# Biases in the casts, and idle matrix products, in the three context attentions of a decoder

**Profile.** The page is one execution under the profiler, slowest core; times in us unless marked ns, Lnnn a source line. Parts: engine busy times, 40 slices in busy tenths (PEclk is TensorE's granted clock), DMA queues, the critical chain, the costliest instruction groups (busy, mean ns, idle before and its releaser), DMA issues. The chain is left out here.

```text
span 1484.1 us, 20703 instructions
## 1 busy us (share of the span) xinstructions
PE 1205.3 (81%) x7934; PEld 671.3 (45%) x7953; DVE 908.7 (61%) x1695; ACT 520.4 (35%) x827; POOL 191.6 (13%) x129
## 2 busy tenths in 40 slices
PE   5798997874555555889899982798999798998997
PEld 4344664321111111523367752345666444665664
DVE  3476567278998998355442258684456753564445
ACT  1254222362332332134343332463226643332322
POOL 0100000204665665100000001000000020000000
PEclk9599998887999999789999995799999999999999
DMA  1620112011433442340011000800110000000111
GB/s 56 128 44 18 36 39 73 5 60 71 141 141 123 141 145 87 90 88 2 1 51 42 31 8 11 160 2 28 38 40 21 32 23 2 1 2 6 38 38 31
DMA packets 61335, 77.72 MB, mean 52 GB/s; under 512 B 6371, under 2 KB 50029, under 8 KB 61110
## 3 DMA queue, kind: packets, MB, share of 16 engines
q1 hardware_dynamic: 61238, 76.40, 17.9%
HBM read 66.16 MB, written 10.22 MB: 51 GB/s over the span
## 5 line engine op out<-in xcount | busy, mean ns | idle before, releaser
L2418 PE MATMUL ps<-mb_hc,ident 128*128 128x512 f32 x256 | 127.0, 618 | 108.6 <-DVE mb_hc L2551 108.6
L2338 POOL TENSOR_TENSOR mb_dbu<-mb_du,mb_b_row 128x1024 f32<-128x1024 f32 x64 | 150.5, 2352 | 165.6 <-DVE ps L2545 88.2
L1180 DVE TENSOR_REDUCE sa_mx<-ps 128x4 f32<-128x1024 f32 x96 | 116.6, 1223 | 65.0 <-PE ps L994 64.4
L2545 DVE TENSOR_TENSOR_SCAN ps<-ps,mb_dbu 128x1024 f32<-128x1024 f32 x64 | 147.1, 2299 | 12.7 <-ACT ps L2483 2.6
L1433 DVE TENSOR_TENSOR ff_hid<-ff_gate,ps 128x512 f32<-128x512 f32 x104 | 71.4, 688 | 115.4 <-PE ps L1382 98.5
L1112 ACT ACTIVATE sa_probs<-ps 128x1024 f32<-128x1024 f32 x96 | 98.4, 1025 | 102.1 <-PE ps L1029 102.1
L2483 ACT ACTIVATE ps<-mb_delta,mb_a 128x1020 f32<-128x1020 f32 x64 | 71.4, 1115 | 168.4 <-DVE ps L2545 160.0
L2418 PEld LDWEIGHTS ps<-mb_hc,ident 128*128 128x128 f32 x256 | 43.4, 189 | 192.2 <-DVE mb_hc L2551 161.6
L1420 ACT ACTIVATE ff_gate<-ps 128x512 f32<-128x512 f32 x104 | 62.0, 598 | 193.3 <-PE ps L1378 193.3
L1394 PEld LDWEIGHTS ps<-ff_ring,ff_hid 128*128 128x128 f32 x832 | 100.6, 192 | 23.5 <-issue 23.5
L1378 PE MATMUL ps<-x_feat,ff_ring 128*128 128x512 f32 x208 | 108.5, 604 | 0.0
(11 more groups left out here) (343 smaller groups left out, 1893.8 us busy)
## 6 DMA issues: line engine op xcount, KB each, us to landing
mb_b_row<-L1a_bc SPq DMA_DIRECT2D x32, 512.0 KB, 4.4
mb_c_row<-L1a_bc SPq DMA_DIRECT2D x32, 512.0 KB, 3.6
ne_ring<-in_L1f_mats SPq DMA_DIRECT2D x8, 512.0 KB, 3.6
ff_ring<-in_L0f_units SPq DMA_DIRECT2D x18, 192.0 KB, 2.4
ff_ring<-in_L3f_units SPq DMA_DIRECT2D x18, 192.0 KB, 2.3
ff_ring<-in_L2f_units SPq DMA_DIRECT2D x16, 192.0 KB, 2.3
sa_rows<-L0x_copies SPq DMA_DIRECT2D x12, 192.0 KB, 4.3
sa_rows<-L1x_copies SPq DMA_DIRECT2D x12, 192.0 KB, 4.1
```

What stands on the lines that cost most here:

```text
L1180: dve.tensor_reduce(mx[:, u % 2, 2 * p:2 * p + 2, :].rearrange("p a t -> p (a t)"), ps[:, 2 * p:2 * p + 2, :].rearrange("p a (t k) -> p (a ...
L2338: pool.tensor_tensor(dbu[:, h, :], du[:, r, h, :], b_row[:, u, :], ALU.mult)\
L2418: last = pe.matmul(ps[:, 4 + 2 * h + n, :], core.ident[:, :], hc[:, h, n * HALF:(n + 1) * HALF], start=False, stop=k // 2 % N == N - 1)
L2545: dve.tensor_tensor_scan(way(HS, r), way(DA, r), way(dbu[:, h, :], r), 0.0, ALU.mult, ALU.add)\
```

**Timings so far.**

- profiled execution, its own time: 1485.98 us
- its span in the profile: 1484.1 us
- granted TensorE clock, mean of the span: 0.921
- TensorE busy: 1205.3 us, 81%
- VectorE busy: 908.7 us, 61%
- ScalarE busy: 520.4 us, 35%
- layer 0's context attention, about: 38 to 170 us of the span
- layer 1's: 606 to 743 us
- layer 2's: 920 to 1040 us

**Computes.**

```python
Q = query @ Wq.T + bq
K = key @ Wk.T + bk
V = value @ Wv.T + bv
...
scores = jnp.einsum('bhqd,bhkd->bhqk', Q, K) / jnp.sqrt(jnp.float32(DK))
scores = jnp.where(mask == 0, -jnp.inf, scores)
weights = jax.nn.softmax(scores, axis=-1)
attn = jnp.einsum('bhqk,bhkd->bhqd', weights, V)
attn = attn.transpose(0, 2, 1, 3).reshape(b, -1, D)
return attn @ Wo.T + bo
```

**Change tried.** The one-row products of the biases are gone, and every cast of queries and keys, of all three parts, adds the bias from a column of one value per partition instead (an activation on ScalarE, a `tensor_scalar` on VectorE). Layer 2's attention has no biases and keeps its plain casts. In all three stages TensorE gets 24 idle products of 128 x 128 x 128 in bf16 behind the waits for casts and constants and ahead of the first scores, and 8, 12 and 6 more in the tail.

```diff
-        self.rows = sb("rows", [1, 2, P])
+        self.bias = sb("bias", [P, 2])
...
                 def project(side, c):
...
-                    n = cols.stop - cols.start
-                    if biased:
-                        pe.matmul(rest(side, c), held.rows[0:1, side, :], core.ident[0:1, 0:1].to_broadcast([1, n]),
-                                  start=True, stop=False, skip_group_check=True)
                     if side == Q:
                         entry.features(pe, c // 2)
                     pe.matmul(rest(side, c), (wq_s, wk_s)[side], (core.x_feat, core.c_feat)[side][:, cols],
-                              start=not biased, stop=False, skip_group_check=True)\
+                              start=True, stop=False, skip_group_check=True)\
                       .then_inc(rest_ready[side][c].sem, 1)
...
                     pe.wait_ge(*part_cast[Q][2 + c](3))
                     pe.wait_ge(*part_cast[K][1 + c](3))
 
+                def keep_busy(products):
+                    for _ in range(products):
+                        pe.matmul(ps[:, PS_SC, 0:P], core.ident16[:, :], core.ident16[:, :], start=True, stop=True)
+
+                keep_busy(24)
+
                 def max_scores(u, p):
...
                 mix(UNITS - 1, 0)
                 mix(UNITS - 1, 1)
+                keep_busy(8)
+                pe.wait_ge(*sig["mixed_taken"](B))
+                keep_busy(12)
                 for t in range(TPB):
+                    if t:
+                        keep_busy(6)
                     pe.wait_ge(*sig["mixed_normed"](B + t))
                     output(2 + t, 6 + t, 7 + t)
...
                 def cast(side, c, part):
                     act.wait_ge(*rest_ready[side][c](part + 1))
-                    act.copy(parts[:, side, part, CHUNKS[side][c]], rest(side, c)).then_inc(part_cast[side][c].sem, 1)
+                    dst = parts[:, side, part, CHUNKS[side][c]]
+                    if biased:
+                        ins = act.activation(dst, rest(side, c), ACT.Identity, bias=held.bias[:, side:side + 1])
+                    else:
+                        ins = act.copy(dst, rest(side, c))
+                    ins.then_inc(part_cast[side][c].sem, 1)
+
+                act.wait_ge(*held.loaded(held_count))
...
                 def cast(side, c, part):
                     dve.wait_ge(*rest_ready[side][c](part + 1))
-                    dve.tensor_copy(parts[:, side, part, CHUNKS[side][c]], rest(side, c))\
-                       .then_inc(part_cast[side][c].sem, 1)
+                    dst = parts[:, side, part, CHUNKS[side][c]]
+                    if biased:
+                        ins = dve.tensor_scalar(dst, rest(side, c), held.bias[:, side:side + 1], None, ALU.add)
+                    else:
+                        ins = dve.tensor_copy(dst, rest(side, c))
+                    ins.then_inc(part_cast[side][c].sem, 1)
 
                 entry.on_vector(dve)
+                dve.wait_ge(*held.loaded(held_count))
```

More of the change, by code:

```diff
@@ L769, in loads @@
         found = [(self.mats[:, :, :], w["mats"])]
-        if "rows" in w:
-            found += [(self.rows[:, :, :], w["rows"]), (self.bv[:, :], w["bv"]),
+        if "bias" in w:
+            found += [(self.bias[:, :], w["bias"]), (self.bv[:, :], w["bv"]),
                       (self.bo[:, :], w["bo"].partition_broadcast(P))]
@@ L2586, in layout @@
     for s in ("L0", "L1"):
-        d[s + "x_rows"] = np.stack([a[s + "_xattn_bq"], a[s + "_xattn_bk"]])[None]
+        d[s + "x_bias"] = np.stack([a[s + "_xattn_bq"], a[s + "_xattn_bk"]], axis=1)
         d[s + "x_bv"], d[s + "x_bo"] = a[s + "_xattn_bv"][BY_LANE].reshape(P, 1), a[s + "_xattn_bo"]
```

**Forecast.** The prediction took one chain through TensorE, then VectorE's constants, to bound the biased stages ahead of the first scores. Its terms, 15.1 - 3 + 3 + 4 = 19 us, less a little for later rows, gave 1473 us, between 1463 and 1483.

**After the run.** The kernel now needs 1.3% less time.

The changed kernel took 1469.95 us (median of 4 runs, 1466.90 to 1471.85) beside 1489.78 us of the kernel before: a ratio of 0.9872 with a 95% interval of 0.9843 to 0.9902, which is faster by 1.3%. The profiled executions have spans of 1484.1 us before and 1465.0 us after, 19.1 us apart, and the two timelines divide these 19.1 us as follows. A stage's head runs from its first projection or bias product to TensorE's first product of scores that reads the rows; its rest runs from there to the first product of the next stage. In the timeline before, layer 0's stage ends by this at 144.62 us and layer 2's at 1016.65, earlier than the rounded times of the table on the profile before (170 and 1040).

The account below looks back on a forecast made before the run.

Parts of the forecast that it names:

- The main cause: In the biased stages, products of one row keep TensorE's clock low, and it recovers without them; no separate size.
- The work taken out: Ahead of the first scores in each biased stage, removing five one-row products shortens TensorE's chain by 5.75 us.
- From the first query projection to the first score: In the biased stages, layer 0 gains up to 7.1 us and layer 1 8, each charged 1.5 for idle products.
- The earlier key projections: Key casts stand ahead of the norm's root on ScalarE; earlier key projections give about 1.5 us per biased stage.
- A clock that stays up into the first scores: At the first scores of all three stages, a clock that stays up gives about 1 to 2 us each.
- The idle products of the tail cost nothing: In the tails of the stages, the idle products lie in waits and cost nothing.
- layer 2's head: Ahead of layer 2's first scores, the 24 idle products fit into 3.88 us of waiting for rows.
- The rival way: Rows' DMAs end the waits, clock stays low; 24 products delay first scores 2.5 us per stage: 1498 us; slower, chance 0.03.

**Why the prediction was right in its sum, and wrong in some of its terms.**

**The main cause, predicted and shown.** The prediction read from the stage without biases that the products of one row keep TensorE's clock low, and that it recovers without them. That is the main cause of the 19.8 us: with as many bias products at the same places in the kernel before, but over 128 rows in place of one, it took 1468.28 us, a ratio of 0.9863 (0.9839 to 0.9887) to the kernel before, where the change as a whole gave 0.9872. The granted clock over layer 0's query projections is 0.50 with one row and 0.88 with 128. It is not that a product of one row is slow in itself: at the full clock one of 256 columns took 0.67 us in its two passes, and so did one of 128 rows. Nor did TensorE lack work: in the kernel before it was busy 14.91 of 15.70 us there and stayed at 1.2 GHz. Layer 0's first key products show the fall itself, in the timeline of the kernel before:

```profile
38.79 0.67 PE L913 MATMUL ps<-ident,held_rows 1*128 1x256 f32 x2 [1.63 <-PEq L1692]
39.39 0.70 PE L917 MATMUL ps<-c_feat,held_mats 128*128 128x256 f32 x2
40.02 1.93 PE L913 MATMUL ps<-ident,held_rows 1*128 1x512 f32 x2
41.87 2.08 PE L917 MATMUL ps<-c_feat,held_mats 128*128 128x512 f32 x2
```

Behind the same wait of 1.63 us the changed kernel stayed at the full clock; here it dropped with TensorE at work without a break. The changed kernel started there 1.9 us earlier, but the start does not decide it: of four kernels that started there within 0.4 us of each other, only the two with products of one row dropped.

| kernel, first 5.0 us of layer 0's stage | from, us | TensorE busy, us | granted clock |
|---|---|---|---|
| before | 38.80 | 5.00 | 0.64 |
| before, with the idle products | 38.50 | 4.96 | 0.64 |
| before, bias products of 128 rows | 38.50 | 4.81 | 1.00 |
| biases in the casts, no idle products | 38.50 | 3.53 | 1.00 |

The products of one row are not the only thing that brings the clock down: in layer 1 of the changed kernel, which has none, it was 0.50 from 601.5 to 608.3 us, and then 0.94 to 612.2. With them it was 0.50 for 15.70 us of query projections and on into the scores. The Trainium skill's page "TensorE: Matmul & The Clock Gate", in its section "Part 1: The HAM clock gate", says that the gate is set by how busy the engine has been recently and that activity releases the throttle. Layer 2's projections agree with that (a clock of 1.00 over 6.00 us, before the change); the stretch of 15.70 us with products of one row does not, if busy is read as in the trace, and there the measurement decides.

**The work taken out (5.75 us per stage, at the low clock).** Right as an account of the old timeline, but not how the gain came: with the clock up, a product costs 0.43 us. A stage's head (from its first projection or bias product to its first product of scores) took 29.44 us in layer 0 and 30.76 in layer 1 before. Moving the biases without idle products left heads of 17.80 and 21.21 us, the products of 128 rows heads of 20.67 and 22.92. By these single traces the work, net of the longer casts, is worth 2.9 + 1.7 = 4.6 us over both stages, of the 21.2 us that the heads gained in all (29.44 + 30.76 - 17.80 - 21.21). It is an estimate: layer 1's head differed by 1.9 us between two traces of one kernel (24.06 and 22.19).

**From the first query projection to the first score (7.1 and 8 us, less 1.5 each for idle products).** Layer 0 went from 16.6 to 9.8 us (44.88 to 54.65), a net gain of 6.9 where 5.6 was forecast: the idle products were charged there but lay in the wait for rows. Layer 1 went from 19.1 to 15.1 us (601.48 to 616.56), a net gain of 4.1 where 6.5 was forecast. The 8 us itself was nearly right: with the biases moved and no idle products it took 11.7 us, 7.4 less than before. What was mis-sized is the charge for the idle products: layer 1 lost 1.0 to 3.2 us to them, where 1.5 was charged, as its head took 22.19 to 24.06 us in three traces with the 24 products and 20.88 and 21.21 in two without.

**The earlier key projections (1.5 us in each stage): a term that was mis-sized.** From the stage's start to the first query projection layer 0 went from 12.8 to 8.0 us, 4.8 gained, because the clock had fallen inside the key products there: with bias products of 128 rows, which add as much work, this part took 9.45 us, so about 3.4 of the 4.8 us are the clock and 1.5 the work. Layer 1 gained 2.3 (10.7 to 8.4).

**A clock that stays up into the first scores (1 to 2 us in each of three stages, 4 in the sum): the step that failed, in layers 0 and 2.** From the first score to the next stage, layers 0, 1 and 2 gained -0.10, 1.71 and 0.09 us. Layer 1's lies within the forecast, and there the time goes with the clock: at a granted clock of 0.87 over the first 30 us from the first score it took 106.27 us (before), at 0.98 104.56 (changed), and over all eight traces from 107.22 at 0.85 to 104.27 at 1.00. The idle products are not needed for most of it: without them it took 105.10 at 0.94. In layers 0 and 2 the clock over the same 30 us rose only from 0.78 to 0.83 and from 0.74 to 0.77, and the time did not follow: in layer 0 it is 76.23 to 76.70 us in all eight traces, at clocks of 0.76 to 0.83. In the kernel before with the idle products alone there was no gain in all, 1490.94 us, a ratio of 1.0018 (1.0001 to 1.0036). The timeline of the changed kernel shows in layer 0 how the clock is lost: between the first scores TensorE waits for VectorE's maxima and shifts, 1.18, 1.16 and 0.51 us, and the same four products that still take 0.39 us at 58.21 take 0.61 from 59.11 on.

```profile
56.43 0.39 PE L996 MATMUL ps<-sa_rows 48*128 48x256 bf16 x4 [1.18 <-DVE sa_mx L1199]
57.98 0.30 PE L1009 MATMUL ps<-ident,sa_shift 128*72 128x128 bf16 x2 [1.16 <-DVE sa_shift L1214]
58.21 0.39 PE L996 MATMUL ps<-sa_rows 48*128 48x256 bf16 x4
59.11 0.61 PE L996 MATMUL ps<-sa_rows 48*128 48x256 bf16 x4 [0.51 <-DVE sa_mx L1199]
```

The full clock reaches the first few products of scores and falls among their gaps. Why the little more of it is worth nothing in layer 0 is not shown. In the stretch at 0.50 of the kernel before, from its first score on, VectorE was busy 11.40 of 12.97 us and TensorE 9.87, so a faster TensorE may only have waited longer for VectorE; that is argued and not tried.

**The idle products of the tail cost nothing: also wrong.** They fit into waits and the tails keep their length, but without them the kernel took 1463.18 us beside 1467.21 with them on the same chip, and the experts behind layer 0 reached their first down product in 14.87 us in place of 17.78: the low clock had moved out of the next stage's own idle products into its router and the first products of the experts. The intervals of the two times overlap, so the 4.0 us are likely and not settled.

**The sum.** 19 us forecast, less a little, and 1473 us; 19.8 us measured (1489.78 - 1469.95), 1469.95 us, inside the range. In the profiled pair the keys' part came out larger by 4.1 us (4.8 + 2.3 - 3), the part from the first query projection to the first score smaller by 0.8 (11.3 for 12.1, with layer 1 measured to its first product that reads the rows), the first scores' smaller by 2.3 (4 - 1.71 + 0.10 - 0.09), and layer 2's head, from which nothing was expected, grew by 1.0. That these errors nearly cancel is luck; the main cause and the way to it are not. In this pair 1.91 us also lie ahead of all changed code, where the unchanged first stage took 36.79 to 41.65 us over all traces; they do not belong to the change.

The rival way, 1498 us because rows would land later than the casts and the clock stay low, held in one half: the rows do end the wait in layer 0 now (1.39 us of waiting behind the idle products, 3.74 without them), but they themselves came earlier with the casts: the first score, which waits for them, starts 17.8 us after the stage does in place of 29.4.

**What to carry to other kernels.**

Before pricing a product of few rows by its columns, look at the granted clock of the stretch in which it stands: here seven small products per stage cost about 4.6 us over two stages as work, net of the longer casts, and 16.6 us through the clock (heads of 60.2 us together with one row, 43.6 with 128). Where such a product cannot be moved into another engine's pass over the same data, filling its rows, by the identity times a column, took most of the gain (1468.28 us, beside 1463.42 with the biases moved and no idle products and 1487.04 before, in one set of runs). Idle products are to be measured at each place alone: here no run showed a net gain from them, and the stage behind them pays if they move the low clock from waiting into work.

**What was not expected of the hardware.**

- A granted clock of 0.50 for 15.70 us on end, twice, with TensorE 95% busy (14.91 and 14.89 us), and 0.88 and 0.91 in the same stretches once the bias products had 128 rows. What else of a product sets the clock was not tried.
- Adding the bias in the cast is not free: 0.473 us on ScalarE in place of 0.373 for 128x256 from PSUM, 0.484 in place of 0.424 on VectorE. All 42 such casts stand in the two biased stages, and their heads still shrank.
- One kernel does not get the same clock each time. In two traces of the changed kernel layer 1's query projections (601.5 to 610.0 us in both) had a granted clock of 0.60 and 0.81, and the stage's head took 24.06 and 22.19 us. The Trainium skill's page "TensorE: Matmul & The Clock Gate", in its section "Part 1: The HAM clock gate", says that the point of the transition differs from run to run, as it depends on where a free-running window lies. The two traces fit that, but they do not show the cause.
